# Gate logits with tokens on partitions, one transpose for the combining weights, a block-diagonal second bias

## The chip, the cores and the metric

One core of a Trainium2 chip. The time is the device time of one execution in microseconds (us); the result of a kernel is the median of its runs. Times inside an execution come from one profiled execution.

## The reference

A transformer layer in fp32 on 16 sequences of 256 tokens with 128 channels: layer norm, causal attention with 16 heads of 8 channels, residual, layer norm, and a mixture of 6 experts, of which each token uses the best two:

```python
gate_logits = jnp.einsum('bsd,de->bse', x, Wg) + bg          # 6 logits per token
topk_w, topk_idx = jax.lax.top_k(gate_logits, 2)
topk_w = jax.nn.softmax(topk_w, axis=-1)
combine = jnp.sum(one_hot(topk_idx, 6) * topk_w[..., None], axis=-2)
h = gelu(jnp.einsum('bsd,edh->ebsh', x, W1) + b1)             # 6 experts, hidden 256
y = jnp.einsum('ebsh,ehd->ebsd', h, W2) + b2
out = x_residual + jnp.einsum('ebsd,bse->bsd', y, combine)
```

All six experts are computed for all tokens; `combine` is zero for the four that a token doesn't use.

## The kernel before

The 16 sequences are worked in 8 pairs (`PAIRS`) of 512 tokens, that is `TT` = 4 tiles of 128 tokens. Each engine has one hand-written instruction list, and semaphores tie the lists together. Nothing is reordered: what waits on an engine holds up all that is queued behind it there. Step p of each list carries the attention of pair p, the expert part of the pair before (f = p - 1) and the front (norm, transposes, q, k, v) of the pair after (p + 1). The expert part of the last pair runs by itself behind the last step; I call that the tail. So step 0 has no gate, steps 1 to 7 have one each, and the tail has one.

The gate of pair f goes as follows. The normalised tokens are transposed at the end of the step before (`transpose_x2`, channels on partitions), and cut into `x_h` (ScalarE) and `x_l` (VectorE), each [128 channels x 512 tokens] in fp32r. `gate_rows` on TensorE (L1036, behind `score(p, 2)`) waits for `x_l` and makes logits with experts on partitions: three matmuls with a [128 x 8] stationary operand and 512 moving columns. ScalarE's `gate_rows` (L558, behind `exp(p, 2)` in its list) adds the gate's bias and copies the 8 x 512 values to SBUF. TensorE's `gate_columns` (L1047, behind `maxima(p, 1, 1, 2)` and `value(p, 1)`) turns them back with four 128 x 128 transposes, in front of `front_x(p + 1)`, the transposes of the next pair's tokens. VectorE's `gate_top` (L758 to L771) copies the logits and takes the best two of each token; behind it in VectorE's list stand `maxima(p, 1, 1, 2)` (L692), `gate_weights` (L777 to L790, which waits for ScalarE's `gate_exp`, L563), `front_qk(p + 1)` (L673, L675), another maximum, `front_v` (L683) and `base`. ScalarE's list after `gate_rows` is `front_x` (L521), `exp(p, 3)` (L547), `gate_exp`, `front_qk` (L529), `weight_rows` (L567), then the gelus.

`weight_rows` on TensorE (L1055) transposes `combine` tile by tile into [6 x 512], ScalarE copies that to `combT`, and `base` (L1062) multiplies it by `b2_sb` [6 x 128], one fp32 matmul per tile; a fp32 matmul shows as two records. `up` (L1075, three fp32r matmuls) is the first expert layer, `lower` (L1087) the second. In the tail `gate_columns` stands behind `up(f, 0)` and `up(f, 1)`, and `weight_rows` behind `up(f, 3)`.

All weights are loaded by SyncE (SP) at the start, in one queue.

Of the kernel before, what the change touches and what calls it, by code (L numbers as in the profile page):

```python
# [28 lines left out]
ALU = mybir.AluOpType  # L29
ACT = mybir.ActivationFunctionType  # L30
# [6 lines left out]
P = 128  # L37
SEQS, T, C = 16, 256, 128
H, D = 16, 8
E, HID = 6, 256  # L40
PAIRS = SEQS // 2
TOK = 2 * T
TT = TOK // P
# [7 lines left out]
BIG = -1.0e30  # L51
# [65 lines left out]
def layer_program(nc, x, w_attn, b_attn, w_proj, b_proj, wg, bg, w1, b1, w2, b2, const, out):  # L117
    with ExitStack() as ctx:
        def sb(name, shape, dt=F32):
            return ctx.enter_context(nc.sbuf_tensor(name, shape, dt))  # L120
# [4 lines left out]
        def sem(name):  # L125
            return ctx.enter_context(nc.semaphore(name))
# [31 lines left out]
        w2_sb = sb("w2_sb", [P, NCH, C])  # L158
        b2_sb = sb("b2_sb", [E, C])
        neg_half = sb("neg_half", [P, TT])  # L160
        neg_one = sb("neg_one", [P, TT])
        eps = sb("eps", [P, TT])
        wait_pad = sb("wait_pad", [1, 1])
        bg_row = sb("bg_row", [1, 8])
        bg_col = sb("bg_col", [8, 1])

# [36 lines left out]
        x_l = sb("x_l", [P, TOK], F32R)  # L203
        logitsT = sb("logitsT", [P, TOK])
        logits = sb("logits", [P, TT, 8])
# [8 lines left out]
        combine = sb("combine", [P, TT, E])  # L214
        combT = sb("combT", [E, TOK])

# [72 lines left out]
        xl_ready = sem("xl_ready")  # L289
        logitsT_ps = sem("logitsT_ps")  # L290
        logitsT_ready = sem("logitsT_ready")
        logits_ps = sem("logits_ps")
# [15 lines left out]
        STACK_IN, SHIFT_IN, V_IN = 16 * (2 * TERMS + 1), 16 * NR, 16 * G * (P // KB)  # L308
        NC_DMA, NWA_DMA, NW_DMA = 1, 2, 9
        x_pairs = x.rearrange("(n s) (t p) c -> n p (s t) c", s=2, p=P)  # L310
# [19 lines left out]
        def _(sp):  # L330
# [6 lines left out]
            def row(v):  # L337
                return v.rearrange("(a n) -> a n", a=1)
# [8 lines left out]
            sp.dma_start(b1_row[:, :], b1.rearrange("e (c p) -> (e c) p", p=P)).then_inc(loaded_w, 16)  # L347
            sp.wait_ge(pool_consts, 2)
            sp.dma_start(wg_f[:, 0:E], wg).then_inc(loaded_w, 16)
            sp.dma_start(bg_row[:, 0:E], row(bg)).then_inc(loaded_w, 16)  # L350
            sp.dma_start(w1_f[:, :, :], w1.rearrange("e c h -> c e h")).then_inc(loaded_w, 16)
            sp.dma_start(w2_sb[:, :, :], w2.rearrange("e (c p) d -> p (e c) d", p=P)).then_inc(loaded_w, 16)
            sp.dma_start(b2_sb[:, :], b2).then_inc(loaded_w, 16)

# [65 lines left out]
        def _(pool):  # L420
            pool.memset(wg_f[:, :], 0.0).then_inc(pool_consts, 1)
            pool.memset(bg_row[:, :], BIG).then_inc(pool_consts, 1)
            pool.memset(neg_half[:, :], -0.5).then_inc(pool_consts, 1)
# [4 lines left out]
            pool.memset(q_stack[0][:, :, :].bitcast(F32), 0.0).then_inc(stacks_set, 1)  # L428
            pool.wait_ge(pool_consts, 5)

# [70 lines left out]
        def _(act):  # L501
# [52 lines left out]

            def gate_rows(p):

                act.wait_ge(logitsT_ps, p + 1)
                nc.scalar.activation(logitsT[0:8, :], up_ps[1][0:8, :], ACT.Identity, bias=bg_col[:, 0:1]).then_inc(logitsT_ready, 1)  # L558

            def gate_exp(p):  # L560
# [4 lines left out]
            def weight_rows(p):  # L565
                act.wait_ge(combT_ps, p + 1)
                nc.scalar.activation(combT[:, :], down[0:E, :], ACT.Copy).then_inc(combT_ready, 1)  # L567

# [6 lines left out]
            def step(p):  # L575
                f, more, prev = p - 1, p + 1 < PAIRS, p > 0
                if more:
                    front_norm(p + 1)
                exp(p, 2)
                if prev:  # L580
                    gate_rows(f)
                if more:
                    front_x(p + 1)
                exp(p, 3)
                if prev:
                    gate_exp(f)
                if more:
                    front_qk(p + 1, 0)
                    front_qk(p + 1, 1)
                if prev:  # L590
                    weight_rows(f)
                if prev:
                    for n in range(4):
                        gelu(f, n)
                exp(p, 4)
                max_rows(p, 1)
                exp(p, 5)
                if prev:
                    for n in range(4, 8):
                        gelu(f, n)  # L600
                for n in range(6, NSP):
                    exp(p, n)
                if prev:
                    gelu(f, 8)
                    gelu(f, 9)
                if more:
                    max_rows(p + 1, 0)
                if prev:
                    gelu(f, 10)
                    gelu(f, 11)  # L610
                if more:
                    exp(p + 1, 0)
                second_norm(p)
                if more:
                    exp(p + 1, 1)
                first_half(p)
# [9 lines left out]
            nc.scalar.activation(b1_col[:, :], att[:, 8:8 + NCH], ACT.Copy).then_inc(bias_cols, 1)  # L626
            nc.scalar.activation(bg_col[:, :], att[0:8, 32:33], ACT.Copy).then_inc(bias_cols, 1)
            nc.scalar.activation(wg_h[:, :], wg_f[:, :], ACT.Copy).then_inc(w_split, 1)
            nc.scalar.activation(w1_h[:, :, :], w1_f[:, :, :], ACT.Copy).then_inc(w_split, 1)
            act.wait_ge(bias_cols, 3)  # L630
            max_rows(0, 0)
            exp(0, 0)
            exp(0, 1)
            act.wait_ge(dve_consts, 4)
            for p in range(PAIRS):
                step(p)
            f = PAIRS - 1
            gate_rows(f)
            gate_exp(f)
# [7 lines left out]
        def _(dve):  # L647
# [105 lines left out]
            def gate_top(p):  # L753
# [3 lines left out]
                reuse(dve, combT_ps, p)  # L757
                nc.vector.tensor_copy(logits[:, :, :], up_ps[1][:, :].rearrange("p (t e) -> p t e", t=TT)[:, :, 0:8]).then_inc(gate_step, 1)  # L758
                dve.wait_ge(gate_step, step + 1)
# [115 lines left out]
            nc.vector.tensor_copy(mask_k[:, :, :], cst[:, None, C_MK:C_MK + KB].to_broadcast([P, 3, KB])).then_inc(dve_consts, 1)  # L875
            nc.vector.memset(logitsT[:, :], 0.0).then_inc(dve_consts, 1)
            dve.wait_ge(bias_cols, 1)
# [26 lines left out]
        def _(pe):  # L904
# [130 lines left out]

            def gate_rows(p):  # L1036

                pe.wait_ge(xl_ready, p + 1)
                reuse(pe, gelus, NCH * p)
                for n, (ww, xx) in enumerate(((wg_h, x_h), (wg_h, x_l), (wg_l, x_h))):  # L1040
                    last = mm(up_ps[1][0:8, :], ww[:, :], xx[:, :], start=(n == 0), stop=(n == 2))
                last.then_inc(logitsT_ps, 1)

            def gate_columns(p):
                pe.wait_ge(logitsT_ready, p + 1)
                for t in range(TT):
                    last = nc.tensor.transpose(up_ps[1][:, t * P:t * P + P], logitsT[:, t * P:t * P + P], ident)  # L1047
                last.then_inc(logits_ps, 1)

            def weight_rows(p):  # L1050

                pe.wait_ge(comb_ready, p + 1)
                reuse(pe, weighted, E * p)
                for t in range(TT):
                    last = nc.tensor.transpose(down[0:E, t * P:t * P + P], combine[:, t, :], ident)  # L1055
                last.then_inc(combT_ps, 1)

            def base(p):

                pe.wait_ge(combT_ready, p + 1)  # L1060
                for t in range(TT):
                    last = mm(down[:, t * C:t * C + C], combT[:, t * P:t * P + P], b2_sb[:, :], start=True, stop=True)  # L1062
                last.then_inc(base_ps, 1)

# [26 lines left out]
            def step(p):  # L1091
                f, more, prev = p - 1, p + 1 < PAIRS, p > 0

                score(p, 2)
                if prev:
                    gate_rows(f)
                maxima(p, 1, 1, 2)
                value(p, 1)
                if prev:
                    gate_columns(f)  # L1100
                if more:
# [101 lines left out]
            pe.wait_ge(bias_cols, 1)  # L1203
            nc.tensor.transpose(att[:, 8:8 + NCH], b1_row[:, :], cst[0:NCH, C_ID:C_ID + NCH])
            mm(att[0:8, 32:33], bg_row[0:1, :], ident[0:1, 0:1], start=True, stop=True).then_inc(bias_ps, 1)
            pe.wait_ge(dve_consts, 4)
            maxima(0, 0, 0, NMAX, banks=(max_ps, score_ps))
# [5 lines left out]
            pe.wait_ge(w_split, 4)  # L1213
            pe.wait_ge(bias_cols, 3)
            for p in range(PAIRS):
                step(p)

            f = PAIRS - 1
            gate_rows(f)
            pe.wait_ge(exps, NSP * PAIRS)  # L1220
            pe.wait_ge(max_done, NMP * PAIRS)
            up(f, 0, banks=last_up)
            up(f, 1, banks=last_up)
            gate_columns(f)
            up(f, 2, banks=last_up)
# [29 lines left out]
```

## Time and profile before

| | |
|---|---|
| median of 3 runs | 504.12 us (503.22 to 504.51) |
| profiled execution | 502.2 us, span of its instructions 500.4 us |
| mean granted TensorE clock | 0.928 |
| busy, share of the span | TensorE matmul 81%, weight load 56%, VectorE 60%, ScalarE 52%, GpSimd 40% |
| chain that ended last | TensorE 40%, VectorE 28%, ScalarE 14%, issue 8%, DMA 5% |

Busy shares say little here, since no engine is full; the chain of work that ended last says which wait counts. The steps in the middle repeat: in steps 2 to 6 each piece of the chain returns after 54 us.

### The profile page before, as it was taken

To read this page: it belongs to the slowest core of one execution; us is meant where nothing else is said; L and a number is where in the kernel's file an instruction comes from. 1 tells how busy PE (TensorE), PEld (TensorE's weight loads), DVE (VectorE), ACT (ScalarE), POOL (GpSimd) and SP (SyncE) were. 2 spreads that over 40 slices of the span, in tenths; PEclk is the share of its full clock that TensorE was granted. 3 is DMA by queue.
4 is the path that set the end of the run, shared out by engine and by line. 5 is a ranking of instruction groups with operands and counts; after the bars stand their busy time and mean duration, and the time that the engine had idled before them with its cause. 6 is when DMAs were issued, how large, how long until landed. Compare 5 with 4: busy or idle time off the path is not lost.

```text
span 500.4 us, 16474 instructions
## 1 busy us (share of the span) xinstructions
PE 403.1 (81%) x7007; PEld 279.0 (56%) x7007; DVE 301.3 (60%) x832; ACT 262.2 (52%) x361; POOL 202.3 (40%) x237
## 2 busy tenths in 40 slices
PE   1447575899979897899889997989789986988696
PEld 1223343475746665576646564666557663756476
DVE  4465455665757666765866585756685575456323
ACT  2205123647575657557573747565755654373351
POOL 6515373443564084516453355507451636100000
PEclk9858675799999999999999999999999998799889
DMA  7532420233014211421033302430141200000000
GB/s 229 148 86 66 114 67 9 63 95 87 3 55 127 68 25 56 118 52 49 5 106 83 83 4 55 127 76 15 36 126 39 54 3 24 2 3 3 21 3 21
DMA packets 32849, 30.10 MB, mean 60 GB/s; under 512 B 4341, under 2 KB 28424, under 8 KB 32648
## 3 DMA queue, kind: packets, MB, share of 16 engines
q1 hardware_dynamic: 32776, 29.05, 21.8%
q8 instruction: 55, 0.90, 0.8%
q14 instruction: 18, 0.15, 0.1%
HBM read 4.52 MB, written 2.10 MB: 13 GB/s over the span
## 4 chain that ended last, share of the span: by engine, by line
PE 40%; DVE 28%; ACT 14%; issue 8%; DMA 5%; SPq 3%; POOL 1%; ACTq 0%; DVEq 0%; POOLq 0%
PE down L1087 10%; DVE neg_max L692 9%; PE up L1075 8%; ACT probs L547 5%; DMA q_stack<-maxT 3%; DVE acc L805 3%; DVE rsum L736 3%; PE score L992 3%; PE max L951 3%; PE att L1009 3%; PE max L959 2%; ACT xn L505 2%; PE att L1026 2%; PE score L985 2%; ACT L547 2%
## 5 line engine op out<-in xcount | busy, mean ns | idle before, releaser
L470 POOL TENSOR_TENSOR p_sum<-p_sum,probs 128x256 f32<-128x256 f32 (+2 forms) x120 | 107.9, 899 | 57.7 <-ACT probs L547 43.8
L692 DVE TENSOR_REDUCE neg_max<-max 128x4 f32<-128x1024 f32 (+3 forms) x93 | 97.3, 1046 | 56.0 <-PE max L959 55.9
L547 ACT ACTIVATE probs<-score 128x1024 f32<-128x1024 f32 (+1 forms) x80 | 75.0, 937 | 79.1 <-PE score L992 78.9
L1087 PE MATMUL down<-w_sb,hidden 128*128 128x128 f32 x720 | 92.6, 282 | 6.2 <-DVE acc L805 6.2
L1087 PEld LDWEIGHTS down<-w_sb,hidden 128*128 128x128 f32 x720 | 85.2, 194 | 13.0 <-issue 8.5
L553 ACT ACTIVATE hidden<-up,b_col 128x512 f32<-128x512 f32 x87 | 58.9, 687 | 42.6 <-PE up L1075 42.4
L805 DVE SCALAR_TENSOR_TENSOR acc<-down,combine,acc 128x128 f32<-128x128 f32 x180 | 50.6, 344 | 44.5 <-PE down L1087 44.5
L470 POOL TENSOR_TENSOR p_sum<-probs 128x896 f32<-128x896 f32 x15 | 31.3, 2090 | 91.9 <-ACT probs L547 91.9
L1009 PE MATMUL att<-probs,v_diag 128*32 128x64 f32 (+7 forms) x1024 | 54.9, 309 | 1.1 <-DVE yT L739 1.1
L1075 PE MATMUL up<-x_h,w_h 128*128 128x512 f32 x87 | 42.6, 490 | 3.9 <-DVE v_tok L683 2.0
L1009 PEld LDWEIGHTS att<-probs,v_diag 128*32 128x32 f32 x1024 | 31.0, 112 | 20.2 <-issue 10.8
L951 PE MATMUL max<-mask_q,ident_b 64*64 64x128 bf16 (+1 forms) x372 | 25.9, 269 | 18.3 <-DVE neg_max L692 11.5
L992 PE MATMUL score<-q_stack,k_stack 64*32 64x256 bf16 (+7 forms) x2048 | 37.1, 237 | 0.3 <-issue 0.3
L951 PEld LDWEIGHTS max<-mask_q,ident_b 64*64 64x64 bf16 x372 | 10.8, 106 | 46.3 <-DVE neg_max L692 26.3
L959 PE MATMUL max<-k_stack,q_stack 64*64 64x256 bf16 (+3 forms) x992 | 35.9, 244 | 0.0
L736 DVE RECIPROCAL rsum<-att 128x256 f32<-128x256 f32 x16 | 28.1, 1757 | 12.3 <-PE att L1019 12.3
L1075 PE MATMUL up<-x_l,w_h 128*128 128x512 f32 x87 | 35.4, 407 | 0.0
L1075 PE MATMUL up<-x_h,w_l 128*128 128x512 f32 x87 | 35.3, 406 | 0.0
L985 PE MATMUL score<-mask_k,ident_b 64*32 64x96 bf16 (+2 forms) x896 | 19.8, 205 | 17.2 <-DMA q_stack<-maxT 8.6
L535 ACT ACTIVATE maxT<-max 24x512 bf16<-24x512 bf16 x16 | 9.4, 587 | 46.2 <-PE max L970 46.2
L434 POOL TENSOR_TENSOR center<-moments,neg_one 128x4 f32<-128x4 f32 x16 | 3.2, 200 | 72.9 <-DVE moments L659 72.9
L985 PEld LDWEIGHTS score<-mask_k,ident_b 64*32 64x32 bf16 x896 | 10.0, 89 | 35.2 <-ACT probs L547 15.3
(146 smaller groups left out, 612.1 us busy)
## 6 DMA issues: line engine op xcount, KB each, us to landing
v_diag<-v_tok SPq DMA_DIRECT2D x128, 64.0 KB, 2.0
q_stack<-q_parts SPq DMA_DIRECT2D x48, 128.0 KB, 2.4
k_stack<-k_parts SPq DMA_DIRECT2D x48, 128.0 KB, 2.4
xs<-L_attn_x SPq DMA_DIRECT2D x8, 256.0 KB, 3.4
layer_out<-acc SPq DMA_DIRECT2D x8, 256.0 KB, 2.5
q_stack<-q_stack SPq DMA_DIRECT2D x8, 128.0 KB, 3.4
w_f<-L_ffn_W SPq DMA_DIRECT2D x1, 768.0 KB
w_sb<-L_ffn_W SPq DMA_DIRECT2D x1, 768.0 KB
```

Of the source, the lines that this page charges most:

```text
L470: pool.tensor_tensor(total, sofar, new, ALU.add).then_inc(key_sums, 1)
L547: nc.scalar.activation(probs[:, u, :, 0:WIDTHS[u]], score_ps[:, :, 0:WIDTHS[u]], ACT.Exp, scale=SCALE).then_inc(exps, 1)
L553: nc.scalar.activation(hidden[:, n % HIDS, :], banks[n % len(banks)][:, :], ACT.Gelu, bias=b1_col[:, n:n + 1]).then_inc(gelus, 1)
L692: nc.vector.tensor_reduce(neg_max[:, b * NQ + qt, :].rearrange("p (r m) -> p r m", r=NR)[:, :, m:m + n], banks[u % len(banks)][:, :, 0:n * ...
L736: nc.vector.reciprocal(rsum[:, :], att[:, T:2 * T]).then_inc(sums_inv, 1)
L805: last = nc.vector.scalar_tensor_tensor(acc[:, t, :], banks[e % len(banks)][:, t * C:t * C + C], combine[:, t, e:e + 1], acc[:, t, :], ALU ...
L951: mm(ps[QB * i:QB * i + QB, r, 0:n * keys].rearrange("p (n k) -> p n k", n=n)[:, :, keys - QB:keys], ident_b[half, half], mask_q[half, 0:n ...
L959: last = mm(ps[QB * i:QB * i + QB, r, m * keys:m * keys + keys], q_stack[p % 2][rows, s, b * T + QB * qt:b * T + QB * qt + QB], k_stack[p ...
L992: last = mm(score_ps[KB * i:KB * i + KB, r, off:off + w], k_stack[p % 2][rows, G * g + i, b * T + KB * j:b * T + KB * j + KB], q_stack[p % ...
L1009: last = mm(att[KB * g:KB * g + KB, KB * j:T], v_diag[p % 2][:, j % G, 2 * b + j // G, KB * g:KB * g + KB], probs[:, u, r, off:off + T - K ...
L1075: last = mm(banks[n % len(banks)][:, :], ww[:, e, c * P:c * P + P], xx[:, :], start=(m == 0), stop=(m == 2))
L1087: last = mm(banks[e % len(banks)][:, t * C:t * C + C], hidden[:, (e * CH + c) % HIDS, t * P:t * P + P], w2_sb[:, e * CH + c, :], start=(c ...
```

## The change

Logits are made with tokens on partitions at once: for each tile of 128 tokens, three matmuls with the tile of `x_h` or `x_l` [128 x 128] as the stationary operand and 8 moving columns of the gate's weights. ScalarE's copy, the four transposes back and the zeroed tile `logitsT` go away; the bias is added by VectorE where it copied the logits (it is now a tile that is the same on all partitions). On TensorE the gate moves behind `maxima(p, 1, 1, 2)`, ahead of `value(p, 1)`. The four tiles of `combine` are transposed as one [128 x 24] operand, and the second bias is stored as a [24 x 512] block-diagonal matrix, so that `base` is one matmul.

```diff
-        NC_DMA, NWA_DMA, NW_DMA = 1, 2, 9
+        NC_DMA, NWA_DMA, NW_DMA = 1, 2, 8 + TT
...
-            sp.dma_start(bg_row[:, 0:E], row(bg)).then_inc(loaded_w, 16)
+            sp.dma_start(bg_t[:, 0:E], row(bg).to_broadcast([P, E])).then_inc(loaded_w, 16)
...
-            sp.dma_start(b2_sb[:, :], b2).then_inc(loaded_w, 16)
+            for t in range(TT):
+                sp.dma_start(b2_sb[E * t:E * t + E, t, :], b2).then_inc(loaded_w, 16)
...
+            pool.memset(b2_sb[:, :, :], 0.0).then_inc(pool_consts, 1)
...
-            def gate_rows(p):
-                act.wait_ge(logitsT_ps, p + 1)
-                nc.scalar.activation(logitsT[0:8, :], up_ps[1][0:8, :], ACT.Identity, bias=bg_col[:, 0:1]).then_inc(logitsT_ready, 1)
...
-                nc.scalar.activation(combT[:, :], down[0:E, :], ACT.Copy).then_inc(combT_ready, 1)
+                nc.scalar.activation(combT[:, :], down[0:TT * E, 0:P], ACT.Copy).then_inc(combT_ready, 1)
...
-                nc.vector.tensor_copy(logits[:, :, :], up_ps[1][:, :].rearrange("p (t e) -> p t e", t=TT)[:, :, 0:8]).then_inc(gate_step, 1)
+                nc.vector.tensor_tensor(logits[:, :, :], up_ps[1][:, 0:TT * 8].rearrange("p (t e) -> p t e", t=TT),
+                                        bg_t[:, None, :].to_broadcast([P, TT, 8]), ALU.add).then_inc(gate_step, 1)
...
-            nc.vector.memset(logitsT[:, :], 0.0).then_inc(dve_consts, 1)
...
-            def gate_rows(p):
+            def gate_logits(p):
                 pe.wait_ge(xl_ready, p + 1)
                 reuse(pe, gelus, NCH * p)
-                for n, (ww, xx) in enumerate(((wg_h, x_h), (wg_h, x_l), (wg_l, x_h))):
-                    last = mm(up_ps[1][0:8, :], ww[:, :], xx[:, :], start=(n == 0), stop=(n == 2))
-                last.then_inc(logitsT_ps, 1)
-
-            def gate_columns(p):
-                pe.wait_ge(logitsT_ready, p + 1)
                 for t in range(TT):
-                    last = nc.tensor.transpose(up_ps[1][:, t * P:t * P + P], logitsT[:, t * P:t * P + P], ident)
+                    for n, (xx, ww) in enumerate(((x_h, wg_h), (x_l, wg_h), (x_h, wg_l))):
+                        last = mm(up_ps[1][:, t * 8:t * 8 + 8], xx[:, t * P:t * P + P], ww[:, :], start=(n == 0), stop=(n == 2))
                 last.then_inc(logits_ps, 1)
...
-                for t in range(TT):
-                    last = nc.tensor.transpose(down[0:E, t * P:t * P + P], combine[:, t, :], ident)
-                last.then_inc(combT_ps, 1)
+                nc.tensor.transpose(down[0:TT * E, 0:P], combine[:, :, :].rearrange("p t e -> p (t e)"), ident).then_inc(combT_ps, 1)
...
-                for t in range(TT):
-                    last = mm(down[:, t * C:t * C + C], combT[:, t * P:t * P + P], b2_sb[:, :], start=True, stop=True)
-                last.then_inc(base_ps, 1)
+                mm(down[:, :], combT[:, :], b2_sb[:, :, :].rearrange("k t c -> k (t c)"), start=True, stop=True).then_inc(base_ps, 1)
...
                 score(p, 2)
-                if prev:
-                    gate_rows(f)
                 maxima(p, 1, 1, 2)
+                if prev:
+                    gate_logits(f)
                 value(p, 1)
-                if prev:
-                    gate_columns(f)
                 if more:
                     front_x(p + 1)
```

In the tail `gate_logits(f)` stands where `gate_rows(f)` stood, and nothing stands where `gate_columns(f)` was.

## Rows read from the trace of the kernel before

**Rows 1.** Page, granted clock of TensorE in 40 slices of 12.5 us.

```profile
PEclk9858675799999999999999999999999998799889
```

**Rows 2.** Chain that ended last, step 4: start us, us, what.

```profile
253.75 0.67 ACT logitsT L558
...
255.16 0.19 DVE logits L758
...
257.95 0.09 DVE gap_s L777
...
259.08 0.76 DVE q_rest L673
...
263.40 0.96 PE up L1075 x3
```

**Rows 3.** Order of time on TensorE, step 4: start us, us, [idle before].

```profile
252.19 0.40 PE L1041 MATMUL up<-x_h,wg_h 128*8 128x512 f32 x1 [1.02 <-DVE x_l L751]
...
253.38 0.68 PE L1009 MATMUL att<-probs,v_diag 128*32 128x224 f32 x12
...
254.95 0.60 PE L913 MATMUL up<-cst,xn 128*128 128x128 f32 x4
...
256.24 1.13 PE L922 MATMUL up<-xnT,wqk 128*128 128x512 f32 x2 [0.20 <-ACT xnT L521]
```

**Rows 4.** Order of time on ScalarE, step 4.

```profile
255.59 0.60 ACT L521 ACTIVATE xnT<-up 128x512 f32<-128x512 f32 x1 [1.18 <-PE up L913]
...
257.05 0.20 ACT L563 ACTIVATE gap_e<-gap 128x4 f32<-128x4 f32 x1
257.46 0.69 ACT L529 ACTIVATE q_parts<-up,bqk 128x512 bf16<-128x512 f32 x1 [0.22 <-PE up L922]
```

**Rows 5.** Order of time on TensorE: matmuls of one moving column, and L922.

```profile
7.18 0.98 PE L1194 MATMUL att<-cst,bqk_rot 1*128 1x1 f32 x4 [7.18 <-DVE bqk_rot L865]
...
12.78 2.05 PE L922 MATMUL up<-xnT,wqk 128*128 128x512 f32 x2 [0.84 <-ACT xnT L521]
```

**Rows 6.** Single lines of code: duration ns min/median/max, first and last start us.

```profile
L1194 PE MATMUL att<-cst,bqk_rot x4: 339/347/347, 7.2 to 7.8; 1*128 1x1 f32 x4
...
L1205 PE MATMUL att<-cst,bg_row x2: 158/162/165, 18.7 to 18.7; 1*8 1x1 f32 x2
...
L1087 PEld LDWEIGHTS down<-w_sb,hidden x720: 186/192/333, 106.7 to 494.4; 128*128 128x128 f32 x180
```

**Rows 7.** Order of time on TensorE, step 4: sixteen full weight loads.

```profile
268.62 2.05 PE L1087 MATMUL down<-w_sb,hidden 128*128 128x128 f32 x16
```

**Rows 8.** Chain that ended last, step 1.

```profile
88.98 1.45 PE up L1041 x3
...
93.29 0.19 DVE logits L758
```

**Rows 9.** Chain that ended last, step 7.

```profile
414.46 0.85 PE up L1041 x3
...
416.96 0.19 DVE logits L758
...
421.78 1.01 PE down L1055 x4
```

**Rows 10.** Chain that ended last, tail.

```profile
469.00 1.40 PE up L1041 x3
...
473.29 0.19 DVE logits L758
...
477.97 1.15 PE down L1062 x8
```

**Rows 11.** Order of time on TensorE, tail.

```profile
476.26 0.60 PE L1055 MATMUL down<-cst,combine 128*6 128x128 f32 x4 [1.62 <-DVE combine L790]
```

**Rows 12.** Order of time on SP and GpSimd, start.

```profile
6.14 2.39 SPq L353 DMA_DIRECT2D b_sb<-L_ffn_b  x1
...
5.21 0.20 POOL L434 TENSOR_TENSOR center<-moments,neg_one 128x4 f32<-128x4 f32 x1 [0.76 <-DVE moments L659]
```

More of the change, by code:

```diff
@@ L158, in layer_program @@
         w2_sb = sb("w2_sb", [P, NCH, C])
-        b2_sb = sb("b2_sb", [E, C])
+        b2_sb = sb("b2_sb", [TT * E, TT, C])
         neg_half = sb("neg_half", [P, TT])
@@ L163, in layer_program @@
         wait_pad = sb("wait_pad", [1, 1])
-        bg_row = sb("bg_row", [1, 8])
-        bg_col = sb("bg_col", [8, 1])
+        bg_t = sb("bg_t", [P, 8])
         xs = [sb(f"xs{n}", [P, TT, C]) for n in range(2)]
@@ L203, in layer_program @@
         x_l = sb("x_l", [P, TOK], F32R)
-        logitsT = sb("logitsT", [P, TOK])
         logits = sb("logits", [P, TT, 8])
@@ L214, in layer_program @@
         combine = sb("combine", [P, TT, E])
-        combT = sb("combT", [E, TOK])
+        combT = sb("combT", [TT * E, P])
         hidden = sb("hidden", [P, HIDS, TOK])
@@ L289, in layer_program @@
         xl_ready = sem("xl_ready")
-        logitsT_ps = sem("logitsT_ps")
-        logitsT_ready = sem("logitsT_ready")
         logits_ps = sem("logits_ps")
@@ L347, in _ @@
             sp.dma_start(b1_row[:, :], b1.rearrange("e (c p) -> (e c) p", p=P)).then_inc(loaded_w, 16)
-            sp.wait_ge(pool_consts, 2)
+            sp.wait_ge(pool_consts, 3)
             sp.dma_start(wg_f[:, 0:E], wg).then_inc(loaded_w, 16)
-            sp.dma_start(bg_row[:, 0:E], row(bg)).then_inc(loaded_w, 16)
+            sp.dma_start(bg_t[:, 0:E], row(bg).to_broadcast([P, E])).then_inc(loaded_w, 16)
             sp.dma_start(w1_f[:, :, :], w1.rearrange("e c h -> c e h")).then_inc(loaded_w, 16)
             sp.dma_start(w2_sb[:, :, :], w2.rearrange("e (c p) d -> p (e c) d", p=P)).then_inc(loaded_w, 16)
-            sp.dma_start(b2_sb[:, :], b2).then_inc(loaded_w, 16)
+            for t in range(TT):
+                sp.dma_start(b2_sb[E * t:E * t + E, t, :], b2).then_inc(loaded_w, 16)
             def stack(p, stacks, parts, terms, n):
@@ L421, in _ @@
             pool.memset(wg_f[:, :], 0.0).then_inc(pool_consts, 1)
-            pool.memset(bg_row[:, :], BIG).then_inc(pool_consts, 1)
+            pool.memset(bg_t[:, :], BIG).then_inc(pool_consts, 1)
+            pool.memset(b2_sb[:, :, :], 0.0).then_inc(pool_consts, 1)
             pool.memset(neg_half[:, :], -0.5).then_inc(pool_consts, 1)
@@ L428, in _ @@
             pool.memset(q_stack[0][:, :, :].bitcast(F32), 0.0).then_inc(stacks_set, 1)
-            pool.wait_ge(pool_consts, 5)
+            pool.wait_ge(pool_consts, 6)
             def inverse_root(mom, mom_sem, eps_out, var_sem, root, root_sem, shift, shift_sem, p):
@@ L626, in _ @@
             nc.scalar.activation(b1_col[:, :], att[:, 8:8 + NCH], ACT.Copy).then_inc(bias_cols, 1)
-            nc.scalar.activation(bg_col[:, :], att[0:8, 32:33], ACT.Copy).then_inc(bias_cols, 1)
             nc.scalar.activation(wg_h[:, :], wg_f[:, :], ACT.Copy).then_inc(w_split, 1)
             nc.scalar.activation(w1_h[:, :, :], w1_f[:, :, :], ACT.Copy).then_inc(w_split, 1)
-            act.wait_ge(bias_cols, 3)
+            act.wait_ge(bias_cols, 2)
             max_rows(0, 0)
@@ L633, in _ @@
             exp(0, 1)
-            act.wait_ge(dve_consts, 4)
             for p in range(PAIRS):
@@ L637, in _ @@
             f = PAIRS - 1
-            gate_rows(f)
             gate_exp(f)
@@ L1094, in step @@
                 score(p, 2)
+                maxima(p, 1, 1, 2)
                 if prev:
-                    gate_rows(f)
-                maxima(p, 1, 1, 2)
+                    gate_logits(f)
                 value(p, 1)
-                if prev:
-                    gate_columns(f)
                 if more:
@@ L1203, in _ @@
             pe.wait_ge(bias_cols, 1)
-            nc.tensor.transpose(att[:, 8:8 + NCH], b1_row[:, :], cst[0:NCH, C_ID:C_ID + NCH])
-            mm(att[0:8, 32:33], bg_row[0:1, :], ident[0:1, 0:1], start=True, stop=True).then_inc(bias_ps, 1)
-            pe.wait_ge(dve_consts, 4)
+            nc.tensor.transpose(att[:, 8:8 + NCH], b1_row[:, :], cst[0:NCH, C_ID:C_ID + NCH]).then_inc(bias_ps, 1)
+            pe.wait_ge(dve_consts, 3)
             maxima(0, 0, 0, NMAX, banks=(max_ps, score_ps))
@@ L1213, in _ @@
             pe.wait_ge(w_split, 4)
-            pe.wait_ge(bias_cols, 3)
+            pe.wait_ge(bias_cols, 2)
             for p in range(PAIRS):
@@ L1218, in _ @@
             f = PAIRS - 1
-            gate_rows(f)
+            gate_logits(f)
             pe.wait_ge(exps, NSP * PAIRS)
@@ L1223, in _ @@
             up(f, 1, banks=last_up)
-            gate_columns(f)
             up(f, 2, banks=last_up)
```

## The prediction

> **What bounds the kernel now.** I read the chain that ended last first, since no engine is full. In a middle step it runs through the gate: ScalarE's copy of the logits, the transposes back, VectorE's copy of the logits, the top two, the combining weights, and then VectorE's work on q, k and v, which ends where up(f, 1) starts [rows 2]. So the gate doesn't run beside the attention; VectorE's list passes through it, and all that is queued behind it there is late by what the gate is late. The order of time on TensorE and ScalarE then shows why it is late. `x_l` is ready at 252.19 [rows 3]; VectorE gets logits only at 255.16 [rows 2], 2.97 us on. Of these ScalarE is the longest part: its copy starts at 253.75, behind a norm and an exponential, though the three matmuls were done before. TensorE's transposes for the next pair (`front_x`, 254.95) stand behind the transposes back, and so are late as well [rows 3]; ScalarE sat idle 1.18 us for them [rows 4]. Last the clock: it is at its upper level (2.4 GHz) from 100 us to 412 us, that is in steps 2 to 6, and falls to the lower one (1.2 GHz) for stretches of step 1, step 7 and the tail [rows 1].
>
> **The new gate on TensorE.** The move of `maxima(p, 1, 1, 2)` ahead of the gate costs nothing: TensorE sat idle 1.02 us there for `x_l`, and from the gate's first matmul to `value(p, 1)` the three matmuls and this maximum together took 1.19 us [rows 3]. Without that cover it would put the gate back by some 0.4 us. Then come 12 pairs of a full weight load (128 columns) with a matmul of 8 columns. No row has this shape. From one side: sixteen full loads with 128 moving columns come in 2.05 us [rows 7], at most 2.05 / 16 = 0.128 a pair, and fewer columns can't make it slower. From the other: four loads of 128 columns with one moving column take 0.98 us [rows 5], of which the last is 0.347 [rows 6], so 0.211 a pair; but that is at the start, where L922 takes 2.05 us for what takes 1.13 us in step 4 [rows 3, 5]: the durations there are those of the lower clock, though the page's first slice shows 9 tenths [rows 1]. At the upper level it is then 0.11 to 0.12. Both meet, and I take 0.115: last matmul starts 11 x 0.115 = 1.27 us after 252.19, plus 0.16 for its own duration [rows 6], so the logits are there at 253.6. Bounds: 0.10 to 0.17 a pair, the latter when half of the loads don't overlap, giving 253.45 to 254.25. A load that doesn't overlap at all is a rival below.
>
> The Trainium skill, TensorE: Matmul & The Clock Gate, section The mechanism (Part 3), says that a weight load overlaps matmuls in flight only where the row group differs. All 12 pairs use all rows, so by that rule each pair would cost its load and its matmul in full. The trace leans the other way: in rows 7 load (0.192 [rows 6]) and matmul, added up, would take far more than 0.128. I give the rule a small chance, as rival C.
>
> **A middle step (2 to 6).** VectorE: logits at 253.6 in place of 255.16, 1.5 us earlier. The bias in the same instruction I cost at nothing (0.19 us with one operand [rows 2]; twice that is the bound, as the operand is 32 wide). TensorE: `value(p, 1)` starts at 253.5, takes 0.68, so `front_x` starts near 254.15 in place of 254.95 [rows 3]: 0.8 earlier. So xnT (255.59), the exponential behind it and `gate_exp` (257.05) come 0.8 earlier too, as ScalarE was waiting for just this [rows 4]: `gate_exp` ends at 256.45. VectorE needs it when it is through the top two and one maximum: the chain has gap_s 2.79 us after the logits [rows 2], so at 256.4. The two meet within 0.1 us; the step gains about 1.35 at that point, and q_rest starts near 257.7, not 259.08 [rows 2]. Its other input, q_parts, ended at 258.15 [rows 4] and now ends at 257.35: no wait. So what is late next is nothing of the front; its slack is 0.4 us. From q_rest on the chain is one of dependent work (k, v, up, maxima, a DMA that ScalarE's copy releases), and everything in it starts from the piece before, so I let the gain stand for the rest of the step: 1.3 us a step, bounds 0.5 (0.17 a pair: 253.6 becomes 254.25, `front_x` is then level with before and VectorE waits for `gate_exp`) and 1.45.
>
> **The combining weights and the bias.** One transpose in place of four saves at most three quarters of 0.60 us [rows 11], 0.45; since the last one's own duration stays, I count 0.3. ScalarE's copy is 128 wide, not 512. The base is 2 records of 512 columns, as L922's 1.13 us [rows 3], against 1.15 for 8 records [rows 10]: nothing. In middle steps none of it counts: base is done before up(f, 1) may start, which waits for v_tok until 263.40 [rows 2]. In step 7 and the tail no front hides it.
>
> **Steps 1, 7 and the tail.** Step 1 runs at the lower clock [rows 1]: 12 x 0.211 = 2.5 us from 88.98, logits at 91.7 against 93.29 [rows 8], 1.6 earlier; but TensorE's `front_x`, behind 2.5 us of gate in place of 1.45 plus the transposes back (about 1.06), gains only 0.45, and through `gate_exp` I take 0.75. Step 7: old, 414.46 to 416.96 [rows 9], 2.5 us, as ScalarE was free; new 1.45, so 1.05 gained; then the weights' transposes at the lower clock (1.01 for four, by the same share 0.6 less [rows 9]) stand on the chain, and the base may give 0.1: 1.75. Tail: at the lower clock, from 469.00 the logits are there at 471.7, not 473.29 [rows 10]: 1.6. TensorE does up(f, 0) to up(f, 3) meanwhile and is then done about when `combine` is, where it sat idle 1.62 us before [rows 11]; one transpose for four adds 0.3. From the base (477.97) on TensorE is the chain to the end, so 1.9. Whether the slow stretch behind that idle time goes away too, I leave to the range (some 4 us at half speed, so up to 2 us more).
>
> **The start.** Three more loads of 3 KB on SP, a broadcast of 128 rows, and a memset on GpSimd. I cost them at nothing. The last weights' load held SP to 8.5 us [rows 12], and the first work that waits for q and k's copies on SP comes after 15 us (L922 starts at 12.78 [rows 5]). GpSimd's memset falls into 0.76 us of idle time [rows 12]. If the cover were gone it is 1 us once. VectorE's memset and ScalarE's bias copy go away off the chain.
>
> **Sum.** 5 x 1.3 + 0.75 + 1.75 + 1.9 = 10.9 us off the profiled 502.2, so 491.3. The median of the runs is 1.9 above the profiled execution; against it I forecast 493.2.
>
> **Rivals.** A, the gate shrinks less: pairs near 0.17, or `gate_exp` behind the exponential takes most of it. Then 0.5 a middle step, 0.3 in step 1, 0.9 in step 7, 1.0 in the tail, 4.7 in all: 499.4. For it speaks that ScalarE and VectorE meet within 0.1 us; against it, that rows 5 and 7 agree. B, no change: something not in the chain, such as SP's queue or GpSimd's sums, stands just behind it and takes the gain back. The chain names no such thing in this stretch: 504. C, slower: weight loads don't overlap matmuls of 8 columns. Then a pair is 0.192 + 0.162 = 0.354 [rows 6], the gate 4.25 us; VectorE gets logits at 256.45, 1.3 late, `front_x` is at 257.1, 2.15 late, and `gate_exp` makes VectorE 1.6 late, in five steps 8, in the slower three some 4 more: 516. It decides from about 0.23 a pair, where `front_x` is about 0.9 late and q_rest where it was. The one-column row, 0.211 even at the lower clock, speaks against it. D, slower: with less streaming work at the gate the clock falls in the middle steps as it does in step 7, where four of the weights' transposes take 1.01, not 0.60 [rows 9, 11]; a stretch of 10 us with a third of its chain on TensorE costs 3 us a step, 15 in all, net 4 above: 508. Against it: the clock is at its upper level in 25 slices on end [rows 1], and the idle time before `x_l` gets shorter, not longer.
>
> **How the numbers follow.** My forecast 0.64, A 0.20, B 0.05, C 0.06, D 0.05. The forecast's own bounds are 1.15 to 1.45 a middle step, 0.4 to 1.0, 1.2 to 2.2, and 1.2 to 4.0: 8.5 to 14.5 in all, so 489.6 to 495.6. With A's upper end the range is 489 to 500, which leaves out less than 2 in 10. A measurement of this kernel tells about 0.3% (1.5 us) from no change. Faster: forecast and A, 0.84; same 0.05; slower 0.11.
>
> **What the profile would show.** Right: 12 records of the gate within 1.3 to 1.5 us in steps 2 to 6; logits about 1.4 us after `x_l`; `gap_s` with no wait over 0.2 us; a middle step of 52.7 us in place of 54; no idle time over 1 us before the weights' transpose in the tail. Wrong: gate pairs above 0.2 us at the upper clock (C); idle time on VectorE before `gap_s` (A); a granted clock below 1 in steps 2 to 6 (D); or logits early and the step still 54 us (B).

## The result and the profile after

The changed kernel takes 500.34 us (median of 5 runs, 499.30 to 500.92) against 504.51 for the kernel before, run beside it: a ratio of 0.9924, 95% interval 0.9912 to 0.9937. One of the five runs of the kernel before took 867.72 us; the median of 504.51 counts it, the ratio doesn't. By the ratio the changed kernel is faster by 0.8%, that is by 3.8 us and not by the 10.9 of the forecast, and its time lies just outside the range (489 to 500). The profiled execution took 500.34 us, its span 498.4, 2.0 under the span before.

I read the granted clock first. The page's row for the changed kernel:

```profile
PEclk9857665599999999799979999999989997699889
```

Before, 25 slices on end stood at 9 [rows 1]. Now there is a 7 at 200 to 212 us, a 7 at 250 to 262 and an 8 at 363 to 375. Each begins at or just behind the new gate, in steps 3, 4 and 6; step 7 and the tail lie longer at the lower level than before. Steps 2 and 5 are undisturbed.

The chain that ended last in step 5, with the clock up (start us, us, what); it answers to [rows 2]:

```profile
308.43 1.51 PE up L1031 x12
...
309.97 0.19 DVE logits L747
...
311.25 0.77 DVE gap L759
...
313.34 0.09 DVE gap_s L767
...
314.46 0.76 DVE q_rest L662
...
318.78 0.97 PE up L1055 x3
```

The logits are there 1.54 us after the gate's first matmul, where the old route took 2.97 [rows 2, 3]. That is the gain that was forecast. But gap_s follows the logits by 3.37 us, not 2.79 [rows 2], and this 0.58 us is lost in one line: the gap of the top two, a subtraction of 4 numbers a partition, shows 0.77 us on the chain. From the gate's start to q_rest it is 6.03 us, where it was 6.89 [rows 2, 3]: a gain of 0.86.

The same chain in step 4, where the clock fell during the gate:

```profile
253.34 1.88 PE up L1031 x12
255.22 1.11 PE att L998 x12
256.33 1.05 PE up L902 x4
...
258.06 2.07 PE up L911 x2
260.13 1.42 PE up L915 x2
...
261.58 0.70 ACT k_parts L528
...
265.37 0.97 PE up L1055 x3
```

VectorE's gate has left the chain. In its place stands TensorE's own work for the next pair, at half speed: L911 takes 2.07 us, not 1.13 [rows 3]. From the gate's start to up(f, 1) it is 12.03 us, against 11.21 before [rows 2, 3]: here the change costs 0.8.

Why the gap is slow is read from the order of time on VectorE and GpSimd around it, step 5:

```profile
310.17 1.81 POOL L469 TENSOR_TENSOR p_sum<-p_sum,probs 128x768 f32<-128x768 f32 x1 [0.81 <-ACT probs L546]
...
311.17 0.84 DVE L759 TENSOR_TENSOR gap<-top 128x4 f32<-128x4 f32 x1
...
312.13 0.72 POOL L469 TENSOR_TENSOR p_sum<-p_sum,probs 128x256 f32<-128x256 f32 x1
```

GpSimd's sum of attention weights ends at 311.98; the gap, begun at 311.17, ends at 312.01, 0.03 us behind it. Being 1.4 us earlier, it now falls into a sum that runs for 0.8 us more. The Trainium skill, SBUF — State Buffer, section Who interferes with whom, has the rule: a VectorE instruction with two SBUF inputs contends with a GpSimd instruction that reads SBUF, as its second input comes through a port that the two share, and whoever comes second waits for the whole instruction of the other. These rows agree.

In all seven steps the gap ends 0.02 to 0.03 us behind one of GpSimd's sums. It did so in the middle steps of the kernel before too, where less of the sum was left (step 4):

```profile
255.87 0.73 POOL L470 TENSOR_TENSOR p_sum<-p_sum,probs 128x256 f32<-128x256 f32 x1
...
256.36 0.26 DVE L769 TENSOR_TENSOR gap<-top 128x4 f32<-128x4 f32 x1
```

The gate itself: one of its three products by its line (duration ns min/median/max, first and last start us), then the start and the end of the gate in step 5, in order of time on TensorE:

```profile
L1031 PEld LDWEIGHTS up<-wg_h,x_h x32: 186/192/338, 89.6 to 470.8; 128*128 128x128 f32 x32
L1031 PE MATMUL up<-wg_h,x_h x32: 252/263/373, 89.6 to 470.8; 128*128 128x8 f32 x32
```

```profile
308.43 0.27 PE L1031 MATMUL up<-wg_h,x_h 128*128 128x8 f32 x1 [0.63 <-DVE x_l L740]
308.56 0.25 PE L1031 MATMUL up<-wg_h,x_l 128*128 128x8 f32 x1
...
309.68 0.25 PE L1031 MATMUL up<-wg_l,x_h 128*128 128x8 f32 x1
```

The first and the last of the twelve start 1.25 us apart, 0.114 us a pair. So loads (0.192) and matmuls (0.263) overlap.

And the tail, chain that ended last, which answers to [rows 10]:

```profile
469.09 2.53 PE up L1031 x12
471.62 1.49 PE up L1055 x3
473.11 2.56 PE score L1055 x6
475.67 0.98 PE max L1055 x3
...
477.46 1.05 PE down L1043 x2
```

For an account of the whole I take the time from one start of `x_l` on VectorE to the next, which is one step, from each trace (us; the tail goes to the end of the span; "low" marks steps 2 to 6 in which the clock fell near the gate). E6, E7 and E10 are experiments told below.

| | before | changed | E6 | E7 | E10 |
|---|---|---|---|---|---|
| up to the first `x_l` | 88.23 | 88.83 | 89.43 | 88.62 | 89.69 |
| step 1 | 55.27 | 55.63 | 55.77 | 53.48 | 56.40 |
| step 2 | 53.96 | 53.45 | 53.27 | 53.65 | 52.51 |
| step 3 | 53.98 | 54.68 low | 53.41 | 53.18 | 52.54 |
| step 4 | 53.94 | 55.09 low | 53.09 | 53.27 | 53.01 |
| step 5 | 54.28 | 53.16 | 53.08 | 53.13 | 52.55 |
| step 6 | 54.05 | 53.73 low | 53.09 | 53.11 | 52.49 |
| step 7 | 54.55 | 53.77 | 52.71 | 54.74 | 53.88 |
| tail | 32.14 | 30.06 | 27.95 | 28.42 | 30.13 |

Before to changed: 0.60 lost in the start, 0.36 in step 1, 0.10 gained in steps 2 to 6 together, 0.78 in step 7, 2.08 in the tail; 2.0 in all. The profiled execution of the kernel before was 1.9 us faster than the median of its runs, that of the changed kernel took its median; so these 2.0 us are what the account explains, and not the whole difference of the medians.

### The profile page after: what moved, and what is told of

The parts are those of the page before. It is cut to its first block, busy times and chain, and to the rows that moved or that the text cites. A ratio compares the mean times of both kernels' runs of the same rounds, so it can differ in the third digit from the quotient of the medians.

```text
span 498.4 us, 16399 instructions
## 1 busy us (share of the span) xinstructions
PE 409.2 (82%) x6973; PEld 282.5 (57%) x6973; DVE 305.2 (61%) x831; ACT 254.6 (51%) x352; POOL 202.3 (41%) x238
## 4 chain that ended last, share of the span: by engine, by line
PE 44%; DVE 24%; ACT 12%; issue 7%; SPq 5%; DMA 4%; POOL 3%; DVEq 0%; ACTq 0%; POOLq 0%
PE down L1067 9%; PE up L1055 8%; DVE neg_max L681 7%; ACT probs L546 5%; DMA q_stack<-maxT 3%; DVE acc L795 3%; DVE rsum L725 3%; PE att L998 3%; PE up L1031 3%; PE score L981 3%; PE max L940 2%; PE up L911 2%; SPq L380 2%; PE att L1015 2%; PE score L974 2%
## 5 line engine op out<-in xcount | busy, mean ns | idle before, releaser
L1067 PE MATMUL down<-w_sb,hidden 128*128 128x128 f32 x720 | 91.5, 280 | 6.2 <-DVE acc L795 6.2
L1067 PEld LDWEIGHTS down<-w_sb,hidden 128*128 128x128 f32 x720 | 83.8, 191 | 13.1 <-issue 8.7
```

The lines of the kernel that those rows point to most:

```text
L1067: last = mm(banks[e % len(banks)][:, t * C:t * C + C], hidden[:, (e * CH + c) % HIDS, t * P:t * P + P], w2_sb[:, e * CH + c, :], start=(c ...
```

## Experiments

Theory F: the clock falls because the new gate streams too little; the three old matmuls streamed 512 columns each, the twelve new ones 8 each. Rival T: it falls from where the gate now lies, or from the idle time around it. Theory G: the gap waits for GpSimd. Medians and ratios against the kernel before, run beside it on the same chip (E1 to E4, E5 to E8 and E9 to E12 each shared a chip and the runs of before):

| | kernel | median us | ratio to before, 95% interval |
|---|---|---|---|
| E1 | gate weights padded to 64 columns | 500.34 | 0.9927 (0.9896 to 0.9957) |
| E2 | combining weights and bias alone | 502.21 | 0.9975 (0.9955 to 0.9995) |
| E3 | new gate alone | 500.33 | 0.9943 (0.9916 to 0.9970) |
| E4 | changed, GpSimd's sums moved | 497.93 | 0.9896 (0.9872 to 0.9921) |
| E5 | changed, again | 498.81 | 0.9913 (0.9881 to 0.9944) |
| E6 | gate weights repeated to 128 columns | 495.99 | 0.9845 (0.9820 to 0.9869) |
| E7 | two useless full matmuls ahead of the gate | 494.50 | 0.9834 (0.9808 to 0.9859) |
| E8 | E4 and the gap's exponential earlier | 498.44 | 0.9890 (0.9867 to 0.9913) |
| E9 | gate weights padded to 128 columns | 496.52 | 0.9871 (0.9840 to 0.9902) |
| E10 | E7 and E8 together | 490.82 | 0.9761 (0.9733 to 0.9788) |
| E11 | E6 and E8 together | 493.56 | 0.9817 (0.9795 to 0.9839) |
| E12 | E10 and ten more useless matmuls in step 7 | 491.21 | 0.9750 (0.9714 to 0.9786) |

**E1.** The moving operand padded with zeros, nothing else (VectorE reads the first 8 of each 64 columns).

```diff
-        wg_f = sb("wg_f", [P, 8])
-        wg_h = sb("wg_h", [P, 8], F32R)
-        wg_l = sb("wg_l", [P, 8], F32R)
+        wg_f = sb("wg_f", [P, 64])
+        wg_h = sb("wg_h", [P, 64], F32R)
+        wg_l = sb("wg_l", [P, 64], F32R)
...
-                        last = mm(up_ps[1][:, t * 8:t * 8 + 8], xx[:, t * P:t * P + P], ww[:, :], start=(n == 0), stop=(n == 2))
+                        last = mm(up_ps[1][:, t * 64:t * 64 + 64], xx[:, t * P:t * P + P], ww[:, :], start=(n == 0), stop=(n == 2))
...
```

> The changed kernel, with the gate's weights padded with zeros to 64 columns (64 moving columns a matmul in place of 8, the same 12 full weight loads). Theory F (few columns): the clock fell in steps 3, 4 and 6 because the gate's 12 matmuls stream only 8 columns each; with 64 the granted clock stays at 1.00 in steps 2 to 6, the gate still takes 1.5 to 1.6 us since the loads set its pace, and all five steps look like steps 2 and 5 of the changed kernel (next gate 53.2 to 53.5 us on, q_rest 6.8 us after x_l starts): about 3.5 to 4 us less than the changed kernel, 496 to 497. Rival T (timing): the clock falls from where the gate lies in time or from idle time around it, whatever it streams; then steps 3, 4, 6 or others fall as before and the time is 499 to 501. Rival S: 64 columns cost more than a load, the gate becomes longer than 1.9 us and the time is over 500 with the clock up.

```profile
PEclk9857566599999999799979999999989997699889
```

From step 1 on the row is all but that of the changed kernel, with the same three falls, and the time is the same. The padding hardly lengthens the gate (logits 2.31 us after `x_l` starts in step 2, 2.28 in the changed kernel). So rival T foretold this run, and theory F, as I had put it, missed. It didn't settle whether the padding was too small, made of zeros, or beside the point.

**E2.** The kernel before with the second half of the change (one transpose for the weights, block-diagonal bias, its loads).

> The kernel before with only the second part of the change: combining weights transposed in one matmul, second bias block-diagonal. Theory: hidden in steps 1 to 6; in step 7 and the tail it saves 0.5 to 0.8 us each; the start may move by 0.5 us either way with VectorE and GpSimd meeting. In all 0.5 to 2 us less than before (502.5 to 504), clock at 1.00 in steps 2 to 6. Rival: it carries most of the gain of the whole change (4 us), 500 to 501.

0.25% faster (1.3 us), clock up in steps 2 to 6. In its profile step 7 takes 52.9 us (54.55 before) and the tail 29.0 (32.1), both with less time at the lower clock, and the start 2.3 more; the middle steps are those of before (54.0). The gain is within what was expected of this part (0.5 to 2 us). How much of it is work saved and how much the clock, the run doesn't tell.

**E3.** The changed kernel with the old weights and bias: the new gate alone.

> The changed kernel with the combining weights and the second bias as in the kernel before: the new gate alone. Theory F: the clock falls in two or more of steps 2 to 6, at the gate, and the time is 501 to 503. Rival: the clock stays up because the transposes and the eight short matmuls of the old weights and bias keep TensorE busy; then about 497 to 498.

```profile
PEclk9856566599999999899989999999989997799899
```

0.57% faster, and the clock falls in steps 3, 4 and 6 as with the whole change. With E2 the two halves make 0.8%, the whole made 0.76%. So the fall comes with the gate, and the transposes and eight short matmuls that E3 keeps do not stop it.

**E4.** Two of GpSimd's sums moved behind its part of the next pair's front.

```diff
-                add_keys(p, 0, 0, 4)
+                add_keys(p, 0, 0, 2)
                 if more:
                     front_third(p + 1)
-                add_keys(p, 0, 4, NKS)
+                add_keys(p, 0, 2, NKS)
```

> The changed kernel with two of GpSimd's key sums of each step (units 2 and 3 of the first half) moved behind GpSimd's part of the next pair's front, so that GpSimd reads nothing when VectorE takes the gap of the top two. Theory G: gap took 0.83 us in steps 2, 5 and 6 because it stood against GpSimd's sum; now it takes 0.14 to 0.2 and q_rest starts 6.2 us after x_l in steps without a fall of the clock, 0.6 us earlier; with the clock falling as in the changed kernel about 1.5 to 2.5 us less, 498 to 499. Rival: gap is slow for another reason and stays at 0.83; or the sums that are moved become late and hold row_sums, and the time is 501 or more.

The gap's line, and VectorE in step 2 (its clock up):

```profile
L759 DVE TENSOR_TENSOR gap<-top x8: 143/146/169, 95.0 to 468.7; 128x4 f32<-128x4 f32 x8
```

```profile
149.49 0.15 DVE L759 TENSOR_TENSOR gap<-top 128x4 f32<-128x4 f32 x1
...
151.17 0.17 DVE L767 TENSOR_SCALAR gap_s<-gap_e 128x4 f32<-128x4 f32 x1 [0.20 <-ACT gap_e L557]
...
152.40 0.75 DVE L662 SCALAR_TENSOR_TENSOR q_rest<-up,bqk,q_parts 128x512 f32<-128x512 f32 x1
```

Theory G holds: the longest gap is 0.17 us, where the changed kernel had 0.84. Steps 2 and 4, in which the clock stayed up, take 52.70 us: 1.3 less than before, which is what the forecast had for a middle step. Only 0.4 of the expected 0.6 reaches q_rest (6.40 us after `x_l` starts, 6.78 in the changed kernel), since gap_s now waits 0.20 for ScalarE. The clock still falls, in steps 3, 5 and 6 of this execution.

**E5.** The changed kernel again, as a measure for the next three on their chip.

> The changed kernel itself, on the same chip as the next three. 499 to 501, the clock falling in two to four of steps 2 to 6.

498.81, the clock falling in steps 3, 4 and 5 this time. Which steps are hit changes between executions.

**E6.** The gate's weights repeated sixteen times along the moving operand, so that nothing streamed is zero.

```diff
-    nc.scalar.activation(wg_h[:, :], wg_f[:, :], ACT.Copy)
+    nc.scalar.activation(wg_h[:, :].rearrange("p (r e) -> p r e", e=8), wg_f[:, None, :].to_broadcast([P, 16, 8]), ACT.Copy)
...
-                        last = mm(up_ps[1][:, t * 8:t * 8 + 8], xx[:, t * P:t * P + P], ww[:, :], start=(n == 0), stop=(n == 2))
+                        last = mm(up_ps[1][:, t * 128:t * 128 + 128], xx[:, t * P:t * P + P], ww[:, :], start=(n == 0), stop=(n == 2))
```

> The changed kernel with the gate's weights repeated 16 times, so that each of the 12 gate matmuls streams 128 columns of data that aren't zero; all 12 together stream 1536 columns, as many as the three matmuls of the kernel before. 64 columns of padding did not keep the clock up. Theory F, in the form that what counts is the amount streamed by full-array matmuls: the clock stays at 1.00 in steps 2 to 6, the gate takes 1.5 to 1.6 us and the time is about 3 us under the changed kernel. Rival T (where the gate lies, or idle time and its phase): the clock falls in two to four of these steps as in the changed kernel, time level with it within 0.3%.

```profile
PEclk9857566599999999999999999999999999799999
```

No fall in steps 2 to 6; the time is 2.8 us under E5, and the intervals of the two don't meet. The logits come 2.34 us after `x_l` starts, in place of 2.28, so 128 columns hardly lengthen the gate either. All five middle steps take 53.1 to 53.4 us, as the undisturbed ones of the changed kernel. Rival T is out: the gate lies where it lay, and the idle time ahead of it is the same 0.63 us (step 5):

```profile
305.72 0.33 PE L1031 MATMUL up<-wg_h,x_h 128*128 128x128 f32 x1 [0.63 <-DVE x_l L740]
```

**E7.** Streaming brought back in another way: two matmuls of 512 columns, where the gate of the kernel before had three.

```diff
+                pe.wait_ge(xh_ready, p + 1)
+                reuse(pe, gelus, NCH * p)
+                for n in range(2):
+                    mm(up_ps[1][:, :], w1_h[:, 0, 0:P], x_h[:, :], start=True, stop=True)
                 pe.wait_ge(xl_ready, p + 1)
-                reuse(pe, gelus, NCH * p)
```

> The changed kernel with two useless full matmuls (512 columns of x_h each, overwritten by the gate) in the idle time in which TensorE waits for x_l. Theory F: they stream what the three old gate matmuls streamed, the clock stays at 1.00 in steps 2 to 6, and since they fit into 0.6 us of idle time the time is about 3 us under the changed kernel. Rival T: the clock falls as before and the time is level with the changed kernel or up to 1 us over it.

Order of time on TensorE, step 4: the two extra matmuls (L1030) fill the wait for `x_l`, and the gate behind them starts each matmul 0.11 us after the last.

```profile
248.97 0.73 PE L1030 MATMUL up<-x_h,w_h 128*128 128x512 f32 x2
249.67 0.27 PE L1034 MATMUL up<-wg_h,x_h 128*128 128x8 f32 x1
249.80 0.25 PE L1034 MATMUL up<-wg_h,x_l 128*128 128x8 f32 x1
249.92 0.25 PE L1034 MATMUL up<-wg_l,x_h 128*128 128x8 f32 x1
```

```profile
PEclk9857666899999999999999999999999998599999
```

No fall in steps 2 to 6, and 4.3 us under E5. Work whose result is thrown away makes the kernel faster. Against E6 the median is 1.5 us lower, but the intervals of the two ratios overlap, and the two profiled executions are level (493.43 and 493.53 us): E7 is 2.3 us shorter in step 1, where the clock came back earlier, and 2.0 longer in step 7. Whether either is due to the extra matmuls I can't say from one profile.

**E8.** E4, with ScalarE's small exponential ahead of the large one.

```diff
-                exp(p, 3)
                 if prev:
                     gate_exp(f)
+                exp(p, 3)
```

> GpSimd's two sums moved as in the run before, and ScalarE's exponential of the gap ahead of the large exponential exp(p, 3) in its list. Theory: with the sums moved, gap_s waited for gap_e (it starts 5.17 us after x_l); with gap_e earlier it starts at 4.9 and q_rest at 6.1 to 6.2 in steps without a fall of the clock, 0.25 us a step, 1 to 1.5 us in all under the kernel with the sums alone moved. Rival: q_rest then waits for q_parts, which comes no earlier, and nothing is gained.

In the steps with the clock up it does what was expected (steps 3 and 5 take 52.55 and 52.49 us, q_rest at 6.17 and 6.18), but the clock fell in steps 2, 4 and 6, and the ratio is that of E4 within the intervals. Its worth shows only together with E7.

**E9.** As E1, with 128 columns of zero padding.

> The changed kernel with the gate's weights padded with zeros to 128 columns. With 64 columns of padding the clock fell, with 128 columns of repeated weights it did not. If the amount streamed decides, it stays at 1.00 in steps 2 to 6 here too and the time is as with the repeated weights, about 496. If it was the zeros, it falls in two to four steps as in the changed kernel, 499 to 500.

```profile
PEclk9856657599999999999999999999999998799799
```

No fall in steps 2 to 6, 6.6 us under the kernel before. So it wasn't the zeros that undid E1: the same padding at twice the width holds the clock. E9 ran on another chip than E1, and no kernel in which the clock falls ran beside it; but the mean granted clock of the kernel before was 0.921 to 0.928 on either chip.

**E10 and E11.** E7 with E8, and E6 with E8.

> Together: the two useless matmuls that kept the clock up, GpSimd's two sums moved, and the gap's exponential ahead of exp(p, 3). Theory: with the clock up each of steps 2 to 6 takes 52.5 us, as the undisturbed ones of the last run but with moved sums, 0.6 us a step under the kernel with the two matmuls alone: 3 us less, 491 to 492. Rival: another wait takes the gain (q_parts, or late sums), 494 to 495.

> The same with repeated weights (128 streamed columns a matmul) in place of the two useless matmuls. 492 to 493.5, 3 us under the kernel with repeated weights alone; rival as before, 495 to 496.

Chain that ended last in E10, step 4:

```profile
251.92 1.48 PE up L1034 x12
...
253.42 0.19 DVE logits L747
...
254.70 0.07 DVE gap L759
...
256.10 0.09 DVE gap_s L767
...
257.32 0.76 DVE q_rest L662
...
261.64 0.97 PE up L1058 x3
```

E10 takes 490.82 us, 2.4% under the kernel before (ratio 0.9761), and beats both kernels; its interval doesn't meet that of E7, which has the same useless matmuls. From the gate's start to q_rest it is 5.40 us (6.03 in step 5 of the changed kernel, 6.89 before [rows 2, 3]), and four of the middle steps take 52.5 us. E11 at 493.56 has nearly the same middle steps (52.5 to 53.0). Against E6, which ran on another chip, its ratio is lower by 0.003, with intervals that overlap: the gain of the two moves isn't shown there.

**E12.** Ten more useless matmuls where TensorE is idle in step 7.

> The run with the two useless matmuls, sums and exponential, and ten more useless matmuls in the idle time of TensorE in step 7, where the clock falls for 7 to 14 us in all kernels so far. If what is streamed before decides there too, that fall goes away and the time is 1.5 to 3 us less than without them, 489 to 490. Rival: the fall has its cause elsewhere or comes later; then level, or up to 1 us more.

Step 7 shrinks in the profile, to 51.38 from 53.88 us in E10, with the fall there cut from 10.2 to 3.4 us; but the medians are level (491.21 and 490.82), and the runs of either scatter over 5 to 6 us. Inconclusive as a gain.

## Why the prediction was wrong

The first step that failed is the one that took the clock for given: "it is at its upper level (2.4 GHz) from 100 us to 412 us, that is in steps 2 to 6". I read that off the kernel before and kept it for a kernel that streams a fraction of the old gate. It was rival D, which I gave 0.05 since the idle time would get shorter. It does get shorter (0.63 us ahead of the gate, not 1.02 [rows 3]), and the clock falls nevertheless. The runs show it with the gate in one and the same place: E6 and E9, which only widen what it streams, and E7, which adds streaming ahead of it, hold the clock in steps 2 to 6; E1 and E3 don't. The mean granted clock of all runs says the same: 0.891 to 0.912 in the 40 runs of the changed kernel, E1, E3, E4, E5 and E8, and 0.916 to 0.940 in the 32 of E6, E7 and E9 to E12. The price is also shown. With the clock up and little else changed (E6), steps 2 to 6 gain 4.3 us; in the changed kernel they gained 0.1. So the falls took back 4.2 us in the profiled execution. D's price (3 us a step, for a fall of 10 us in each) was too high: three steps of five were hit, by falls of 3.4 to 6.8 us, and a fall cost 0.6 to 2.0 us (53.73 to 55.09 against 53.1).

The second is a term that was mis-sized, "the chain has gap_s 2.79 us after the logits", carried over from the old place. At the new place it is 3.37 us in step 5 (313.34 - 309.97), because the gap meets GpSimd's sum. A middle step with the clock up gains 0.86, not 1.3: 2.2 us over five steps. E4 measured the term as it would have been: 52.70 us a step, the forecast's 1.3. In the old trace the gap was already 0.26 us long in the middle steps and 0.14 in the tail, and I didn't ask why. Rival B had named GpSimd's sums, and I put it at 0.05 since the chain named no such thing: the wait stood in VectorE's own row.

Then the shorter terms. Step 1: forecast 0.75, measured a loss of 0.36. The logits came 1.56 us earlier after `x_l`, as worked out, but the clock came back at 97.3 us, not at 93.6, and q_rest started later after `x_l` than before (9.29 us, 8.87). The 0.45 for `front_x` didn't follow from the numbers beside it either, as 1.45 and 1.06 make the same 2.5; measured it is 0.31. Step 7: forecast 1.75, measured 0.78. The clock was low for 13.7 us there, not 10.2, and gap_s itself, which reads one tile only, stood 1.30 us against GpSimd, where it had been 0.59:

```profile
415.79 6.53 POOL L469 TENSOR_TENSOR p_sum<-p_sum,probs 128x128 f32<-128x128 f32 x6
...
419.48 1.30 DVE L767 TENSOR_SCALAR gap_s<-gap_e 128x4 f32<-128x4 f32 x1
```

So `combine` starts 7.47 us after `x_l`, against 7.69 before: of the 0.95 us by which the logits are earlier there, 0.22 is left. Moving the sums doesn't help in step 7 (E4: gap_s 1.30). With the exponential earlier too (E8, E10 to E12) gap_s takes 0.16, but the wait only moves on, to `pick` behind it, and `combine` starts 7.68 us after `x_l` (E8):

```profile
418.25 3.09 POOL L469 TENSOR_TENSOR p_sum<-p_sum,probs 128x640 f32<-128x640 f32 x3 [0.38 <-ACT probs L546]
...
418.27 0.16 DVE L767 TENSOR_SCALAR gap_s<-gap_e 128x4 f32<-128x4 f32 x1
418.47 1.40 DVE L770 TENSOR_TENSOR pick<-cst,top_f 128x24 f32<-128x24 f32 x1
```

Tail: forecast 1.9, measured 2.08, but not by the path described: the idle time of 1.62 us before the weights' transpose went, as said, while the clock was low for 6.8 us, nearly from the gate's start on, and the later fall behind that idle time, which I had left to the range, went away; that the sum came out near is in part luck. With the clock up through the first part (E6) the tail is 27.95 us, 4.2 under before. The start: forecast nothing, measured 0.6. The first `x_l` comes at 88.6 to 90.6 us in all the kernels with the new gate, and at 88.23 in the one profile before, so the new loads may cost something; it isn't shown.

Added up against the sum: 6.4 us missing in steps 2 to 6 (4.2 clock, 2.2 gap), 1.1 in step 1, 1.0 in step 7, 0.6 in the start, 0.2 over in the tail; 8.9 of the 10.9.

What held. The pairs of load and matmul start 0.114 us apart at the upper clock (step 5) and 0.215 at the lower (step 1), as worked out from the full loads and the one-column row (0.115 and 0.211). So rival C is out. It was the rule of the Trainium skill, TensorE: Matmul & The Clock Gate, section The mechanism, that a weight load overlaps matmuls in flight only where the row group differs; these rows don't bear it out. The logits are ready 1.54 us after the gate begins (forecast 1.41). One transpose and one bias matmul change nothing in the middle steps, and with the clock's part they are worth 1.3 us in all (E2). A's wait of VectorE for ScalarE is real: with the clock up it is 0.20 us, once the gap is quick (E4), and in steps 3 and 4 of the changed kernel, where the clock fell, it was 1.0. And the 1.3 us a middle step, once the clock stays up and the gap is out of GpSimd's way (E4, E10, E11). That E11 takes 493.56, near the forecast's 493.2, is no confirmation: the forecast needed both and had them only in its rivals D and B, E11 moves the exponential as well, and by its ratio it is 9.2 us under the kernel before, not 10.9.

Open: why a given step is hit and the next not (steps 3, 4 and 6, then 3, 4 and 5), and what sets the falls in step 1, step 7 and the tail, which differ from kernel to kernel without a pattern that I could test.

## What to carry to other kernels

A shape with a full stationary operand and few moving columns is cheap by its own duration, but it takes streaming away from TensorE, and here the clock answered in the work behind it. So a change of shape is judged by the granted clock of the next 10 us too, and idle time or spare columns near it may be worth filling with useless work, as in E6 and E7. When a small VectorE operation is moved in time, look at what GpSimd does at the new time: the price of such an operation can lie in its neighbour's row, and a wait that is moved out of one row can turn up in the next (`pick` in E8). And a row that is twice its usual length in the old trace (0.26 for 0.14) was here a wait that grew.

## What the runs showed of the hardware

Columns that nobody needs cost next to nothing: the gate took 0.06 us more with 128 moving fp32r columns than with 8, at 0.116 us a pair in place of 0.114. And whether a small operation waits can hang on hundredths of a microsecond: in step 0 of the changed kernel the last part of the row maxima began 0.02 us after GpSimd's sum and took 1.02 us, where in the kernel before it came together with that sum and took 0.19. The starts alone don't tell it, though: gap_s in step 7 of E8 also began 0.02 us after a sum, and took 0.16.

```profile
55.73 1.59 POOL L469 TENSOR_TENSOR p_sum<-p_sum,probs 128x384 f32<-128x384 f32 x2 [2.13 <-ACT probs L546]
...
55.75 1.02 DVE L698 TENSOR_TENSOR max_parts<-max_rest,max_parts 128x32 bf16<-128x32 f32 x1
```
